# The value products of an attention pipeline before or behind the shifted score fill

**Profiler page.** One profiled execution on the slowest core, in us unless ns is written; L12 is line 12 of the kernel. 1 busy time (PEld: TensorE's weight loads), 2 busy tenths in 40 slices (PEclk: granted clock), 3 DMA queues, 4 the chain that ended last, 5 costly groups with the idle time before them and its releaser, 6 DMA issues. The chain is left out here.

```text
span 512.9 us, 7885 instructions
## 1 busy us (share of the span) xinstructions
PE 425.9 (83%) x2874; PEld 239.8 (47%) x2874; DVE 315.2 (61%) x506; ACT 228.2 (44%) x290; POOL 127.2 (25%) x143
## 2 busy tenths in 40 slices
PE   1549893793679999999986996999999999999990
PEld 1337682572233434444433443455555644555550
DVE  6963599994777788887842679562223265222336
ACT  3527924421046777777775147442222424222222
POOL 2442444579722333233342003010000100000000
PEclk9969996898558999999999999899999999999996
DMA  8926466522112122121107000000000002000002
GB/s 307 427 106 217 132 209 225 191 93 62 32 38 58 37 61 55 44 64 33 34 10 281 1 0 1 0 1 0 0 0 0 0 1 82 0 0 0 0 0 82
DMA packets 21404, 36.98 MB, mean 72 GB/s; under 512 B 3584, under 2 KB 15872, under 8 KB 19328
## 3 DMA queue, kind: packets, MB, share of 16 engines
q1 hardware_dynamic: 21376, 36.60, 21.1%
HBM read 28.07 MB, written 8.39 MB: 71 GB/s over the span
## 5 line engine op out<-in xcount | busy, mean ns | idle before, releaser
L851 DVE TENSOR_REDUCE mx<-pair 128x2 f32<-128x1024 f32 (+2 forms) x96 | 97.1, 1043 | 26.3 <-PE pair L750 26.3
L822 ACT ACTIVATE probs<-pair,scale_e 128x1024 f32<-128x1024 f32 x80 | 88.5, 1113 | 37.9 <-PE pair L764 37.8
L1228 DVE SCALAR_TENSOR_TENSOR hid<-up_ps,us_n,silu 128x512 f32<-128x512 f32 x32 | 24.0, 751 | 83.5 <-PE up_ps L1031 83.0
L1031 PE MATMUL gate_ps<-x2T,gate_t 128*128 128x512 f16 x256 | 62.5, 388 | 2.0 <-ACT x2T L1062 2.0
L710 POOL TENSOR_SCALAR_AFFINE_SELECT probs<-probs 128x512 f32<-128x512 f32 x64 | 39.8, 634 | 91.9 <-ACT probs L822 91.9
L1031 PE MATMUL up_ps<-x2T,up_t 128*128 128x512 f16 x256 | 61.3, 383 | 0.0
L406 PE MATMUL proj<-xT,w_sb 128*128 128x512 f32 x192 | 53.2, 439 | 9.3 <-DVE full L558 7.7
L1013 PE MATMUL down_ps<-w_sb,hidH 128*128 (+1 forms) x128 | 56.2, 439 | 2.4 <-DVE hidL L1231 2.4
L742 PE MATMUL pair<-w_sb 48*128 48x512 f16 (+3 forms) x256 | 38.0, 335 | 16.7 <-PEq L134 11.3
L1013 PE MATMUL down_ps<-w_sb,hidL 128*128 (+1 forms) x128 | 50.6, 395 | 0.0
L406 PEld LDWEIGHTS proj<-xT,w_sb 128*128 128x128 f32 x192 | 40.6, 216 | 19.5 <-issue 10.7
(11 more groups left out here) (117 smaller groups left out, 576.1 us busy)
## 6 DMA issues: line engine op xcount, KB each, us to landing
raw<-in_gateT SPq DMA_DIRECT2D x4, 1024.0 KB, 11.9
raw<-in_downT SPq DMA_DIRECT2D x4, 1024.0 KB, 6.3
q_parts<-parts SPq DMA_DIRECT2D x24, 128.0 KB
k_parts<-parts SPq DMA_DIRECT2D x24, 128.0 KB
w_sb<-q_parts SPq DMA_DIRECT2D x32, 96.0 KB, 2.6
w_sb<-k_parts SPq DMA_DIRECT2D x32, 96.0 KB, 2.7
v_sb<-in_x SPq DMA_DIRECT2D x8, 256.0 KB, 4.2
raw<-in_upT SPq DMA_DIRECT2D x2, 1024.0 KB, 5.8
```

The costliest lines, as they stand in the source:

```text
L822: act.activation(probs[:, g % 2, u, :, :], bank_of("exp", g, u)[:, :, :], ACT.Exp, scale=scale_e[:, 0:1]).then_inc(a_exp, 1)
L851: dve.tensor_reduce(maxima[:, :, pairs[0]:pairs[-1] + 1, r], bank_of("max", n, u)[:, :, 0:len(pairs) * w].rearrange("p a (j t) -> p a j t" ...
L1031: mm = pe.matmul(banks[a][:, :], w[:, kt, bass.ds(ht * P, P)], x2T[:, part, kt, b * L:(b + 1) * L], start=kt == 0 and part == 0, stop=kt = ...
L1228: dve.scalar_tensor_tensor(out=hid[:, a, :], in0=u_ps[a][:, :], scalar=us_n[:, bass.ds(ht, 1)], in1=silu[:, a, :], op0=ALU.mult, op1=ALU.m ...
```

**Starting point.**

| | us |
|---|---|
| median of 3 executions | 510.71 (510.52 to 514.27) |
| the profiled execution's own time | 514.58 |
| span of the profile | 512.9 |
| TensorE matmuls busy | 425.9 (83%) |
| VectorE busy | 315.2 (61%) |
| ScalarE busy | 228.2 (44%) |
| GpSimd busy | 127.2 (25%) |

**Computes.**

```python
# attention: 32 heads of 16 features, causal
q, k, v = x @ Wq.T + bq, x @ Wk.T + bk, x @ Wv.T + bv      # split into heads
scores = einsum('bhqd,bhkd->bhqk', q, k) / sqrt(16)
att = softmax(where(causal, scores, -inf))
out = einsum('bhqk,bhkd->bhqd', att, v) ... @ Wo.T + bo
# feed-forward, ternary weights, hidden size 2048
ffn = bitlinear(silu(bitlinear(x, gate_w)) * bitlinear(x, up_w), down_w)
# the block
x = x + layernorm(attn(layernorm(x)))
x = x + layernorm(ffn(layernorm(x)))
```

**Modification.** Inside one unit TensorE now executes the part of the value product between the fill for the maximum and the shifted fill. It came behind both. No instruction is added, removed or resized, and the order in which the fills take the three PSUM tensors stays as it was; the order on the other engines doesn't change.

```diff
                     for u in range(FM):
                         if n < NG:
                             scores(n, u)
+                        if 3 <= n < NG + 3 and u < PVS:
+                            products(n - 3, u)
                         if 2 <= n < NG + 2 and u < FS:
                             shifted(n - 2, u)
-                        if 3 <= n < NG + 3 and u < PVS:
-                            products(n - 3, u)
                         if u == 1 and 1 <= n <= NG:
                             pe.wait_ge(a_max, FM * n)
```

**Outcome.** The kernel now needs 2.1% more time.

The kernel with the change took 523.41 us (518.73 to 524.51, six executions), the kernel before 511.56 us in the same runs. The ratio is 1.0208 with a 95% interval from 1.0154 to 1.0262, which on 511.56 us is 10.6 us more (7.9 to 13.4).

What follows compares the result with a forecast made beforehand. The loop from first value product through shifted fills, exponentials and clearing to the next first product was taken as bound; 0.45 us a round over 13 rounds (6 us) plus 1.5 us gave 7.5 us: 518.0 us, range 511.5 to 522.5.

Steps and rivals of the forecast that it cites:

- A round gets longer by 0.45 us: On the loop through TensorE, ScalarE and GpSimd: 0.32 + 0.79 - 0.66 = 0.45 us more per round, 6 us over 13 rounds.
- 0.79 us for the fourth product: On TensorE, the fourth shifted fill comes behind the fourth product, about 0.79 us later each round.
- The waits for VectorE that the products would cover: Two shifted fills wait 0.28 and 0.38 us for a bank; the product would cover both, saving about 0.66 us.
- ScalarE can't absorb a later fourth fill: The fourth exponential had only 0.27 us idle before it, then ScalarE runs 2.66 us without a gap.
- The first shifted fill behind the waiting product costs 0.32 us: On TensorE, the first shifted fill, which used the product's wait for GpSimd, now comes behind that product: about 0.32 us.
- The first product still can't start before the clearing: Each round's first value product still waits for GpSimd to clear the later keys; that wait was 0.33 us.
- The last two rounds add 1.5 us: In the last two rounds ScalarE leads and its fills start later, adding about 1.5 us.
- The rival that the prediction named: Products fill all TensorE waits, exponentials run in slack: 0.66 us off each of 13 rounds, 502 us; faster by over 1%: 0.08.
- three banks: TensorE was said to fill three PSUM banks in turn for the maximum and for the exponential, over sixteen rounds.

**Why the prediction was right about the direction and short in size.**

The main cause of the slowdown is that one loop through TensorE, ScalarE and GpSimd got longer, and with it each full round of attention. TensorE executes a group's first product of probabilities and values, then the fills that hold the shifted scores (shifted fills); ScalarE turns each fill into probabilities (the five exponentials of a group); GpSimd clears the later keys behind the last one, and only then may the next group's first product start. The change puts 1.10 us more of TensorE's work between the first product and the fourth exponential: the first shifted fill and the fourth product. In the kernel before, TensorE waited for VectorE in between, and that left 0.53 us of room: it is 4.75 us from the first product to the fourth exponential there, but 4.22 in a round where the first product came 0.9 us late and the waits were gone. The new order used up the room, the way became 5.32 us, and the round 8.68 us instead of 8.17. With the new order in the full rounds alone, and the rounds at the end of attention left as they were, the kernel took 1.28% longer, about 6.6 of the 10.6 us. Which chain held the old round at 8.17 us was not traced. The members of the loop, from the traces (a round has six units, and the four products stand in units 0 to 3):

| kernel | first product to fourth exponential, us | from there to the next first product, us | round, us | ratio to the kernel before |
|---|---|---|---|---|
| before | 4.75 | 3.42 | 8.17 | 1 |
| new order | 5.32 | 3.36 | 8.68 | 1.0208 |
| new order in unit 0 alone | 4.75 | 3.42 | 8.17 | 1.0012 |
| in unit 3 alone | 5.24 | 3.37 | 8.61 | 1.0212 |
| in units 0 to 2 | about 4.98 | about 3.31 | 8.29 | 1.0111 |
| new order, first product not waiting for the last clearing | 5.37 | 2.68 | 8.04 | 0.9995 |

(The fourth exponential of units 0 to 2 is taken as the middle of the row that holds it and the third.)

- *A round gets longer by 0.45 us.* Right: 0.51 us. What stands newly between the first product and the fourth exponential was put at 0.32 us for the first shifted fill and 0.79 us for the fourth product, and measured 1.10 us for both (5.32 less 4.22). The waits for VectorE that the products would cover are gone in the profile after, but they were worth 0.53 us and not 0.66: the 0.28 and 0.38 us were idle time of the weight loads, and of the matmuls behind them one shows 0.21 us and the other none. So the way there grew by 0.57 us, and the way back was 0.06 us shorter.
- *ScalarE can't absorb a later fourth fill.* Right. With the fourth product alone ahead of its fill, ScalarE stood idle for 1.16 us before the fourth exponential (0.27 before), and the round took 8.61 us.
- *The first shifted fill behind the waiting product costs 0.32 us.* Right as a term of the sum, but it can't be read as a cost of its own: with only that product moved the round stayed at 8.17 us and the kernel within 0.4% of the one before. The waits for VectorE behind it had room for it. What costs is what goes beyond that room: unit 3 alone 0.44 us a round, units 0 to 2 0.12 us, and the two together 0.51.
- *The first product still can't start before the clearing.* Right. With that wait taken out of the new order the round was 8.04 us, and the whole kernel as fast as before.
- *The last two rounds add 1.5 us.* This is the term that was mis-sized. The trace after shows 3.1 us more there: 0.80 us in one interval between copies of the sums (7.69 instead of 6.89) and 2.33 us in the next (8.95 instead of 6.62). About 1.4 us of them are waits, as forecast: with only the first product moved, and the clock at 1.00, the two intervals took 0.68 and 0.72 us more. The rest, about 1.6 us, appeared where the granted clock fell to 0.81, for which the prediction had no term. That the lower clock can cost as much shows with the old order in these rounds (the change in the full rounds alone): the same interval took 8.00 us at 0.79 instead of 6.62 at 1.00. Whether the change brings the fall about stays open.

The forecast was 518.0 us with a range up to 522.5; the median of 523.41 us lies above it. In the same runs the kernel before took 0.85 us more than in those that the forecast started from; counted from the kernel before, the range goes up to 11.8 us more, and 10.6 us lies in it. The rest of the miss is in the size: 7.3 us forecast (its terms add up to 7.5), 10.6 us measured (7.9 to 13.4). The traces show 9.3 us, of which 6.2 us lie in the full rounds and just before them, where 6 were forecast, and 3.1 us in the last rounds, where 1.5 were. The rival that the prediction named, exponentials in slack and 502 us, did not come: the round got longer, and ScalarE stood idle for 1.16 us ahead of the fourth exponential where the fourth product alone was moved. What the prediction calls three banks are three PSUM tensors of two banks each; nothing in its sum hangs on that.

That TensorE is the busiest engine, with 37.88 of 40.80 us of the full rounds before, said nothing about this change, since its work did not change. The Trainium skill, Perfetto Trace Analysis, Optimization Strategy, has one find the gaps of the engine in question and what blocks it there, and then make that start sooner or finish faster. The change answered two such gaps, of 0.28 and 0.38 us, with other work of the same engine instead. The trace shows both gaps closed and the round 0.51 us longer, since the work that was moved ahead lay on the loop that sets the round.

**What to carry to other kernels.**

When work is moved in one engine's queue to cover a wait, follow the loop that closes from one round to the next through all engines, and count on it what now stands ahead of the member that other engines wait for. A filler belongs behind the instruction that feeds the chain with no slack, even if the engine then waits visibly for another: here moving the fourth product ahead of the fourth fill cost 0.44 us a round with everything else left alone. Waits on such a loop are room that the first part of the added work uses up and the rest does not: here 0.53 us of 1.10. A move that fits into the room costs nothing alone (the first product ahead of its fill: 8.17 us a round, as before), and tells little of what it costs together with others.

**What the runs showed of the hardware.**

Near the end of attention, where TensorE waits for ScalarE and GpSimd, its granted clock fell in some traces. In the interval before the last but one copy of the sums it was 1.00 in the kernel before (6.62 us), with the new order in unit 0 alone (7.34 us), and with the new order whose first product doesn't wait for the last clearing (6.58 us), where it fell to 0.68 in the next interval (5.30 us instead of 4.81). It was 0.81 with the new order (8.95 us), 0.79 with it in the full rounds (8.00 us), 0.66 with it in the last rounds (10.11 us), 0.65 in unit 3 alone (9.72 us) and 0.64 in units 0 to 2 (9.56 us). Two shifted fills of one size in one round of the kernel after, each with the product behind it, where the clock changed, the second at the lower level:

```profile
276.20 0.39 PE L764 MATMUL pair<-w_sb 50*128 50x512 f16 x2
276.52 0.97 PE L786 MATMUL o_ps<-probs,vals 128*32 128x256 f32 x8
277.43 0.61 PE L764 MATMUL pair<-w_sb 50*128 50x512 f16 x2
277.97 1.50 PE L786 MATMUL o_ps<-probs,vals 128*32 128x384 f32 x8
```

The product of 128 x 384, 0.85 us in the full rounds, took 1.50 us. The Trainium skill, TensorE: Matmul & The Clock Gate, Part 1, gives the array two clocks, 1.2 and 2.4 GHz; the trace agrees in that the fill takes either 0.39 us, with the clock at its higher level, or 0.61, with it at the lower. Ahead of the fall, TensorE's matmuls had been idle for 1.48 us before the transposes and for 1.05 us before the first product of that round. The trace with the new order in unit 0 alone had 1.29 and 1.04 us there and kept its full clock, and the one with the change in the full rounds alone lost it behind shorter waits, 0.58 us before the transposes and 0.84 us before the first fill, where the kernel before had 0.61 and 0.91 us and kept it. So neither the order in these rounds nor the length of these waits decides it by itself. No run isolated what does.

The times of these kernels also spread with the same instructions, from 513.38 to 520.81 us with the change in the last rounds. What part of that the clock at the end of attention has stays open. It can't be all: the first copy of the sums, ahead of which at most one full round differs between the kernels, started anywhere between 157.03 and 163.18 us in the eight traces. The lengths of the rounds hold from trace to trace better than the time of a whole execution does: each of the twelve took 8.68 us in both traces that have the whole change in them.
